# Attention probabilities turned by scaled diagonals instead of the identity

## The chip, the cores and the metric

The kernel runs on one core of a Trainium2 chip. The metric is the device time of one execution, in microseconds (us). Before the change the median of three runs is 783.16 us (782.89 to 786.64).

## The reference, cut to what matters

A block of three parts is computed for 8 sequences of 256 tokens with 256 channels: half a mixture-of-experts feed-forward layer, an attention layer with 16 heads, and the same feed-forward layer again. Each part adds its output to `x`. The change lies in the attention alone:

```
q  = (rms_norm(h @ w_qa.T) @ w_qb.T)      # 16 heads, 128 plain + 64 rotated channels
q_pe = q_pe * cos + rotate_half(q_pe) * sin
scores = einsum('bhqd,bhkd->bhqk', q_full, k_full) * scale
scores = where(causal, -inf, scores)
attn = softmax(scores)                     # exp(s - max) / sum of exp(s - max)
out  = einsum('bhqk,bhkd->bhqd', attn, v)
```

The softmax divides each row (one query) by the sum of its exponentials. `h` is the layer-normalised `x`.

## The kernel before, in words

Each engine has its own instruction stream, written out by hand, and the streams are joined by semaphores. The attention works on one sequence (b, 8 of them) after another, and in each on four groups of four heads (gi): 32 steps, numbered c = 4b + gi. The function `sequence` of each engine holds one sequence's four steps; `pairs` runs sequence 0 by itself, 1 to 6 in a hardware loop of two sequences per turn, and 7 by itself. The weights of queries and keys are folded, so that a query has 64 latent and 64 rotated channels per head.

In step c the order on TensorE (PE) is: the scores of step c, in three units (`scores`, line 875 for unit 0: queries 0 to 127 of four heads against keys 0 to 127; units 1 and 2 with `split3`, lines 463 to 465: queries 128 to 255 of two heads each against all 256 keys); the head outputs of step c-1 (`head_outputs`, lines 898 and 901); the queries of step c+1 (`queries`, tiles j = 0 and 1, into banks B6 and B7); the output projection of step c-1 (`out_projection`); the transposition of query tile 0 (`transpose_queries`, line 859); that of the probabilities of unit 0 (`transpose_probs`, line 890, four blocks of 128x128); that of query tile 1; those of units 1 and 2. Steps with gi = 1, 2, 3 hold some work for the next sequence behind the scores: `transpose_x` (line 827), `down_projections`, `transpose_latents` (line 844).

VectorE (DVE) does, in step c: at gi = 0 `variances` of the next sequence (lines 1589 to 1597); `maxima` of three units (lines 1667, 1668); `reciprocals` of unit 0 (line 1673); `low_outputs` (otl, line 1681 through the helper at 1273), for which the output projection waits; `reciprocals` of unit 1; `rotate_queries` of step c+1 (lines 1653 to 1655, three multiplications for each j, out of the bank with the queries into `qsb` and `rt2`, behind a wait for ScalarE's copy out of the same bank); `reciprocals` of unit 2; `low_queries` (qtl), for which the scores of units 1 and 2 of step c+1 wait; and `normalise` (xn2, line 1602) at the end of gi = 0.

ScalarE (ACT) does the exponentials of the units (line 1174, with the sums of the rows as a by-product), `high_outputs`, `copy_queries` (line 1159) between the exponentials of units 1 and 2, and the copies of what TensorE has turned (`high_queries`, `copy_probs`).

GpSimd (POOL) does in step c: `rstd_of` at gi = 0; `probabilities` of unit 0 (line 1866: the exponentials in `prob` times the reciprocal of their row's sum, 128x512); `rms_of` at gi = 2; `probabilities` of unit 1; `add_rotation` of step c+1 (line 1860, two tiles), for which `transpose_queries` waits; `probabilities` of unit 2; in sequence 0 three tiles of `combine_first` (lines 1873, 1875) in each step, the sums by which the first feed-forward layer is added to `x`. At the end of sequence 0 DVE waits until GpSimd has finished all of these (line 1770), and then begins step 4 with `variances`.

`tr` is `nc.tensor.transpose`: the tile is loaded as weights and the identity is streamed past it; `mm` is `nc.tensor.matmul`.

## Time and profile before

| | |
|---|---|
| median of three runs | 783.16 us |
| profiled execution, its own time | 784.36 us |
| its span, first to last instruction | 782.4 us |
| mean granted TensorE clock | 0.968 |
| PE busy | 699.4 us (89%) |
| DVE busy | 558.0 us (71%) |
| ACT busy | 448.6 us (57%) |
| POOL busy | 359.2 us (46%) |

Busy times are those of the profiled execution, shares are of its span. The time of that execution is 1.96 us above its span: this lies before the first and behind the last instruction. The attention's steps run from about 223 to 593 us of the span.

### The profile page before, as it was taken

The page shows a single profiled execution, that of the slowest core. Times are in us where ns is not written, and L with a number is a line of the kernel's source. Part 1 is how long each engine was busy: PE and PEld are TensorE (multiplying, and loading weights), DVE is VectorE, ACT ScalarE, POOL GpSimd, SP SyncE. Part 2 cuts the span into 40 slices and gives each one's busy share as a digit, 9 for nine tenths or more (in the row PEclk, how much of TensorE's full clock was granted, in tenths as well). Part 3 has the DMA queues.
Part 4 walks back from the last instruction along what each step waited for, and adds up shares of the span by engine and source line. Part 5 has one row for each costly group of instructions (what it writes and reads, how often), then busy time and mean ns, then how long its engine had stood idle before and what let it go on. Part 6 is the DMA issues. An engine that isn't in the chain of part 4 may idle for free.

```text
span 782.4 us, 17218 instructions
## 1 busy us (share of the span) xinstructions
PE 699.4 (89%) x4706; PEld 605.8 (77%) x4706; DVE 558.0 (71%) x1717; ACT 448.6 (57%) x1439; POOL 359.2 (46%) x476
## 2 busy tenths in 40 slices
PE   4999899999769879999999999999997897999991
PEld 2798789888658768778787878878885797999981
DVE  5876777775656867778797787878665854677755
ACT  5534346565337657677776777767675322566640
POOL 2466225455036745434434543543442564355545
PEclk9799999999889999999999999999999999899996
DMA  9533149972402100000000000000003342344437
GB/s 316 226 121 103 58 134 268 283 236 82 149 0 81 42 1 2 1 3 0 0 0 0 0 0 0 0 0 0 1 2 134 146 151 87 99 130 137 120 124 246
DMA packets 40837, 68.14 MB, mean 87 GB/s; under 512 B 10000, under 2 KB 27888, under 8 KB 39472
## 3 DMA queue, kind: packets, MB, share of 16 engines
q1 hardware_dynamic: 33952, 48.15, 20.2%
q0 software_dynamic: 6816, 19.15, 6.5%
q8 instruction: 33, 0.54, 0.3%
q14 instruction: 36, 0.29, 0.1%
HBM read 41.85 MB, written 28.63 MB: 90 GB/s over the span
## 4 chain that ended last, share of the span: by engine, by line
PE 42%; issue 24%; POOL 18%; DVE 10%; DMA 3%; ACT 2%; POOLq 0%; SPq 0%; DVEq 0%; ACTq 0%
PE B L463 10%; PE B L465 8%; PE B L464 8%; POOL prob L1866 8%; POOL xs_d L1804 4%; POOL qsb L1860 3%; PE B L890 2%; PE B L737 2%; PE B L859 2%; DVE nmax L1668 2%; DVE B L1667 1%; PE B L875 1%; DMA yg<-yt_d 1%; PE B L780 1%; PE B L779 1%
## 5 line engine op out<-in xcount | busy, mean ns | idle before, releaser
L1866 POOL TENSOR_TENSOR prob<-prob,rcp 128x512 f32<-128x512 f32 x96 | 98.8, 1040 | 150.7 <-DVE rcp L1673 150.7
L1174 ACT ACTIVATE prob<-B,nmax 128x128 f32<-128x128 f32 (+1 forms) x256 | 106.1, 431 | 34.2 <-DVE nmax L1668 34.2
L1823 POOL DMA_INDIRECT yt_d<-yb,dest x78 | 77.2, 990 | 89.1 <-ACT yb L1106 77.1
L1804 POOL DMA_INDIRECT xs_d<-xn,slot x64 | 66.0, 1031 | 50.7 <-issue 32.3
L1668 DVE TENSOR_REDUCE nmax<-B 128x2 f32<-128x512 f32 (+1 forms) x96 | 66.4, 692 | 3.3
L1273 DVE TENSOR_TENSOR qtl<-B,qth 128x512 fp32r<-128x512 f32 x32 | 22.1, 690 | 62.9 <-ACT qth L1164 62.9
L463 PE MATMUL B<-we_h,rxh 128*128 x156 | 59.1, 379 | 4.9 <-DVE rxl L1273 2.2
L890 PE MATMUL B<-ident,prob 128*128 128x128 f32 x384 | 57.7, 280 | 0.3 <-ACT pt L1182 0.3
L859 PE MATMUL B<-ident,qsb 128*128 128x128 f32 x256 | 40.3, 281 | 16.6 <-POOL qsb L1860 16.5
L1174 ACT ACTIVATION_READ_ACCUMULATOR prob<-B,nmax 128x1 f32 x256 | 55.0, 215 | 0.0
L1093 ACT ACTIVATE rsilu<-B 128x176 f32<-128x176 f32 x78 | 24.8, 317 | 52.0 <-PE B L465 52.0
L1667 DVE TENSOR_TENSOR B<-B,mask 128x256 f32<-128x256 f32 (+1 forms) x96 | 49.4, 515 | 4.2 <-PE B L465 2.2
L465 PE MATMUL B<-we_h,rxl 128*128 x156 | 51.1, 328 | 0.0
L464 PE MATMUL B<-we_l,rxh 128*128 x156 | 51.0, 327 | 0.0
L1860 POOL TENSOR_TENSOR qsb<-qsb,rt 128x256 f32<-128x256 f32 x64 | 46.1, 736 | 8.9 <-DVE rt L1655 8.9
L1273 DVE TENSOR_TENSOR rxl<-B,rxh 128x256 fp32r<-128x256 f32 x78 | 33.1, 425 | 23.6 <-ACT rxh L1086 23.2
L890 PEld LDWEIGHTS B<-ident,prob 128*128 128x128 f32 x384 | 44.6, 144 | 5.0 <-issue 4.1
L1106 ACT ACTIVATE yb<-B,sel 128x256 f32<-128x256 f32 x78 | 37.0, 474 | 19.4 <-PE B L780 17.4
L859 PEld LDWEIGHTS B<-ident,qsb 128*128 128x128 f32 x256 | 29.0, 144 | 23.2 <-issue 23.0
L463 PE MATMUL B<-gs_h,xh 128*128 128x352 f32 x128 | 43.4, 339 | 0.0
L1027 ACT ACTIVATE silu<-B 128x352 f32<-128x352 f32 x32 | 14.9, 464 | 49.4 <-PE B L465 49.4
L464 PE MATMUL B<-gs_l,xh 128*128 128x352 f32 x128 | 42.8, 335 | 0.0
(243 smaller groups left out, 2417.2 us busy)
## 6 DMA issues: line engine op xcount, KB each, us to landing
xs<-xs_d SPq DMA_DIRECT2D x78, 136.0 KB
yg<-yt_d SPq DMA_DIRECT2D x16, 256.0 KB, 4.6
we_raw<-in_we SPq DMA_DIRECT2D x4, 704.0 KB, 9.6
xs_d<-in_padrows SPq DMA_DIRECT2D x16, 136.0 KB, 2.9
keep_d<-web SPq DMA_DIRECT2D x8, 256.0 KB
yg_kv<-yt_d SPq DMA_DIRECT2D x8, 256.0 KB, 2.7
web<-keep_d SPq DMA_DIRECT2D x2, 1024.0 KB, 9.8
out<-x SPq DMA_DIRECT2D x16, 128.0 KB, 3.9
```

The lines of the kernel that those rows point to most:

```text
L463: mm(out_, lh, rh, start=start, stop=False, **kw)
L464: mm(out_, lh, rl, start=False, stop=False, **kw)
L465: return mm(out_, ll, rh, start=False, stop=stop, **kw)
L859: last = tr(B[6 + j][:, h * P:(h + 1) * P], qsb[:, j, h, :], ident[:, :])
L890: last = tr(B[PROB_BANK[u]][:, i * P:(i + 1) * P], prob[:, u, src * P:(src + 1) * P], ident[:, :])
L1174: last = fn(prob[:, u, i * w:(i + 1) * w], B[u][:, i * w:(i + 1) * w], ACT.Exp, bias=nmax[:, u, i:i + 1], accum_out=rsum[:, u, i:i + 1])
L1667: link(V.tensor_tensor(diag, diag, mask[:, :].unsqueeze(1).broadcast_to([P, nh, P]), ALU.add))
L1668: V.tensor_reduce(nmax[:, u, 0:nh], s_, AX.X, ALU.max, negate=True).then_inc(v_m, 1)
L1804: G.indirect_dma_start(out=xs_d[:, :], out_offset=bass.IndirectOffsetOnAxis(slot[:, t, j:j + 1], 0), in_=xn[:, t, :], in_offset=None).then ...
L1823: G.indirect_dma_start(out=yt_d[:, :], out_offset=bass.IndirectOffsetOnAxis(dest[:, s % 4:s % 4 + 1], 0), in_=yb[:, s % NY, :], in_offset= ...
L1860: G.tensor_tensor(qsb[:, j, :, KVL:P], qsb[:, j, :, KVL:P], rt2[:, j, :, :], ALU.add).then_inc(g_q, 1)
L1866: G.tensor_tensor(place, place, rcp[:, u, 0:nh].unsqueeze(2).broadcast_to([P, nh, 512 // nh]), ALU.mult).then_inc(g_n, 1)
```

## The change

Four things are changed.

1. GpSimd no longer multiplies the exponentials. It writes `diag`: for each head of a unit the identity times the reciprocals, a 128x128 matrix with a query's reciprocal on the diagonal (four for unit 0, two each for units 1 and 2). TensorE turns the raw exponentials by a plain product with that matrix in the identity's place: `mm` instead of `tr`.
2. `rotate_queries` of DVE stands ahead of `reciprocals` of unit 1, and waits no more for ScalarE's copy; ScalarE's copy of a tile waits for the rotation of it, and stands behind the exponentials of unit 2. `add_rotation` of GpSimd stands ahead of unit 1.
3. `variances` of the next sequence stands behind `reciprocals` of unit 2 in gi = 0, and GpSimd's `rstd_of` at the end of that step.
4. GpSimd's `rms_of` in gi = 2 stands behind units 0 and 1 and the rotation.

```diff
+        sb("before_diag", [P, 8 * P], c=late)
+        diag = sb("diag", [P, 4 + (NUNIT - 1) * 2, P], c=late)
...
+        DIAG = (0, 4, 6)
...
-                        src = i if u == 0 else 2 * (i % 2) + i // 2
-                        last = tr(B[PROB_BANK[u]][:, i * P:(i + 1) * P], prob[:, u, src * P:(src + 1) * P], ident[:, :])
+                        src, head = (i, i) if u == 0 else (2 * (i % 2) + i // 2, i % 2)
+                        last = mm(B[PROB_BANK[u]][:, i * P:(i + 1) * P], prob[:, u, src * P:(src + 1) * P],
+                                  diag[:, DIAG[u] + head, :], start=True, stop=True)
...
                         act.wait_ge(t_q, 2 * c + j + 1)
+                        act.wait_ge(v_q, 2 * c + j + 1)
...
                         exponentials(c, 1)
+                        exponentials(c, 2)
                         if not end:
                             copy_queries(c + 1)
-                        exponentials(c, 2)
-                        if not end:
                             high_queries(c + 1, 0)
...
                         dve.wait_ge(t_q, 2 * c + j + 1)
-                        dve.wait_ge(a_q, 2 * c + j + 1)
...
-                        if not last:
-                            if gi == 0:
-                                if first:
-                                    dve.wait_ge(v_c, 2 * TPS)
-                                variances(b + 1)
...
-                        reciprocals(c, 1)
                         if not end:
                             rotate_queries(c + 1)
+                        reciprocals(c, 1)
                         reciprocals(c, 2)
+                        if gi == 0 and not last:
+                            if first:
+                                dve.wait_ge(v_c, 2 * TPS)
+                            variances(b + 1)
...
-                def probabilities(c, u):
+                def scales(c, u):
+
                     pool.wait_ge(v_r, 3 * c + u + 1)
                     nh = 4 if u == 0 else 2
-                    place = prob[:, u, :].rearrange("p (h n) -> p h n", h=nh)
-                    G.tensor_tensor(place, place, rcp[:, u, 0:nh].unsqueeze(2).broadcast_to([P, nh, 512 // nh]),
-                                    ALU.mult).then_inc(g_n, 1)
+                    G.tensor_tensor(diag[:, DIAG[u]:DIAG[u] + nh, :], ident[:, :].unsqueeze(1).broadcast_to([P, nh, P]),
+                                    rcp[:, u, 0:nh].unsqueeze(2).broadcast_to([P, nh, P]), ALU.mult).then_inc(g_n, 1)
...
-                        if gi == 0:
-                            if not last:
-                                rstd_of(b + 1)
-                        probabilities(c, 0)
+                        scales(c, 0)
+                        if not (last and gi == NHG - 1):
+                            add_rotation(c + 1)
+                        scales(c, 1)
                         if gi == 2 and not last:
                             rms_of(b + 1)
-                        probabilities(c, 1)
-                        if not (last and gi == NHG - 1):
-                            add_rotation(c + 1)
-                        probabilities(c, 2)
+                        scales(c, 2)
+                        if gi == 0 and not last:
+                            rstd_of(b + 1)
```

## Rows read from the trace of the kernel before

**Rows 1.** Busy time by stretch: all steps, one looped sequence; PE, PEld, DVE, ACT, POOL, clock

```profile
223.00:600.00 377.00, 351.23 (x2400) 288.84 (x2398) 281.59 (x762) 261.65 (x955) 175.99 (x210) 0.99 0.03 7
345.50:391.37 45.87, 44.16 (x305) 36.33 (x303) 35.83 (x100) 33.17 (x122) 20.35 (x24) 1.00 0.00 1
```

**Rows 2.** Waits, whole trace: total us, times, longest us

```profile
POOL prob L1866 <- DVE rcp L1673: 150.7, 32, 7.0
PE B L859 <- POOL qsb L1860: 16.5, 30, 3.9
```

**Rows 3.** Waits, 300 to 530 us of the span

```profile
PE B L859 <- POOL qsb L1860: 8.0, 20, 0.6
```

**Rows 4.** Groups by line and form, count, busy us, mean ns of one

```profile
L890 PE MATMUL B<-ident,prob 128*128 128x128 f32 x384 | 57.7, 280 | 0.3 <-ACT pt L1182 0.3
L875 PE MATMUL B<-kt,qt 128*128 128x128 f32 x256 | 34.5, 278 | 0.0
L1866 POOL TENSOR_TENSOR prob<-prob,rcp 128x512 f32<-128x512 f32 x96 | 98.8, 1040 | 150.7 <-DVE rcp L1673 150.7
L1860 POOL TENSOR_TENSOR qsb<-qsb,rt 128x256 f32<-128x256 f32 x64 | 46.1, 736 | 8.9 <-DVE rt L1655 8.9
```

**Rows 5.** PE in order of time, end of step 10: start us, us, instruction

```profile
354.84 0.28 PE L465 MATMUL B<-wvo_h,otl 128*128 128x256 f32 x1
355.45 0.63 PE L859 MATMUL B<-ident,qsb 128*128 128x128 f32 x4 [0.33 <-POOL qsb L1860]
356.35 0.60 PE L859 MATMUL B<-ident,qsb 128*128 128x128 f32 x4
356.79 1.17 PE L890 MATMUL B<-ident,prob 128*128 128x128 f32 x8
357.80 1.06 PE L875 MATMUL B<-kt,qt 128*128 128x128 f32 x8
358.69 0.38 PE L463 MATMUL B<-th,qth 128*128 128x256 f32 x1
```

**Rows 6.** PE in order of time, next sequence's x in step 13

```profile
381.31 0.66 PE L827 MATMUL B<-ident,xn 128*128 128x128 f32 x4 [0.25 <-DVE xn L1602]
```

**Rows 7.** All engines in order of time, behind the maxima of step 13

```profile
385.99 0.66 DVE L1273 TENSOR_TENSOR otl<-B,oth 128x512 fp32r<-128x512 f32 x1
386.14 2.04 POOL L1866 TENSOR_TENSOR prob<-prob,rcp 128x512 f32<-128x512 f32 x2 [6.91 <-DVE rcp L1673]
386.75 0.42 DVE L1653 TENSOR_TENSOR qsb<-B,cos 128x256 f32<-128x256 f32 x1
387.29 0.28 DVE L1655 TENSOR_TENSOR rt<-B,sin 128x128 f32<-128x128 f32 x1
388.14 1.42 POOL L1860 TENSOR_TENSOR qsb<-qsb,rt 128x256 f32<-128x256 f32 x2
388.09 0.48 ACT L1174 ACTIVATE prob<-B,nmax 128x256 f32<-128x256 f32 x1
388.47 0.28 PE L465 MATMUL B<-wvo_h,otl 128*128 128x256 f32 x1
```

**Rows 8.** Step 0: PE in order of time, then busy time and clock by stretch

```profile
232.54 1.09 PE L859 MATMUL B<-ident,qsb 128*128 128x128 f32 x4 [3.87 <-POOL qsb L1860]
232.00:235.00 3.00, 2.46 (x12) 2.49 (x13) 0.00 (x0) 1.06 (x2) 2.92 (x5) 0.50 0.00 0
```

**Rows 9.** Step 4, the first behind sequence 0, PE and DVE in order of time

```profile
274.04 1.06 PE L875 MATMUL B<-kt,qt 128*128 128x128 f32 x8
278.00 0.75 DVE L1589 BATCH_NORM_STATS2 ast<-x 128x6 f32 x2 [3.35 <-POOL x L1875]
279.32 0.70 DVE L1667 TENSOR_TENSOR B<-B,mask 128x512 f32<-128x512 f32 x1
283.62 0.39 PE L463 MATMUL B<-wvo_h,oth 128*128 128x256 f32 x1 [3.20 <-DVE otl L1273]
```

**Rows 10.** Waits, 223 to 300 us of the span

```profile
PE B L463 <- DVE qtl L1273: 1.7, 2, 1.2
```

## The prediction

> **What bounds the kernel now.** I read the busy time by stretch first. Over the attention's steps PE is busy 351.2 of 377 us, in a looped sequence 44.16 of 45.87 us, with the full clock granted; the next engine, DVE, has 35.83 us there, GpSimd 20.35 [rows 1]. So a step of 45.87 / 4 = 11.47 us is a nearly closed stream of matmuls, and the other engines matter only where PE waits for them. The list of waits says where. Its longest entry, 150.7 us, is GpSimd's wait for the reciprocals [rows 2]: idle time of an engine that is free 56% of a sequence, which costs nothing by itself, though the chain of waits on the page passes through GpSimd. What counts is that PE stands before the transposed query tile 0 for `qsb` of GpSimd, 30 times, 16.5 us in all [rows 2], 20 of them in the looped sequences, 8.0 us [rows 3]. The reason is to be seen in step 13: GpSimd multiplies two units of probabilities (2.04 us from 386.14), and only then, at 388.14, begins the rotation, whose DVE inputs of tile 0 were there at 387.57 [rows 7].
>
> The change therefore trades GpSimd's latency, a little of which is on PE's path, for work of PE, all of which is. I cost the two against each other.
>
> **Part 1, products for transpositions.** There are 384 records of the transposition: 3 units x 4 blocks x 32 steps, one for each block [rows 4]. A true f32 product of the same size is at line 875: 4 a step, 128 in all, but 256 records [rows 4]: TensorE does it in two passes. The mean of a record is 280 and 278 ns, which says nothing of the stream, since neighbours overlap. The starts tell it: eight transpositions from 355.45 to 356.35 take 0.90 us, 0.112 each, with the change from queries to probabilities among them; the four of the queries from 356.35 to 356.79 take 0.110 each. The eight records of line 875 from 357.80 to 358.69 take 0.89 us, 0.111 a record, so 0.2225 a product [rows 5]. A turned block thus costs 0.2225 instead of 0.110 us: 0.1125 x 12 = 1.35 us a step, 1.35 x 32 = 43.2 us. Nothing hides it, PE being the full engine. Bounds: at the least a product in one pass (0), at the most two passes and a pause between kinds of matmul; between lines 890 and 875 I see none (0.134 us of pause falls between the two units in the group of eight: 357.80 - 356.79 - 8 x 0.110; it stays). I take 43.2, with 38 to 48 for passes that pack a little better or worse.
>
> The Trainium skill, page "TensorE: Matmul & The Clock Gate", section "Terms", says that the transposing mode is four times faster for FP32. By that rule a product would cost four transpositions. The row shows two, and a kernel's own row goes before; I keep four as a rival below.
>
> GpSimd's share: unit 0 stays a 128x512 multiplication (1.04 us); units 1 and 2 become 128x256. No such row with both inputs repeated exists; the nearest are 0.736 us (128x256, line 1860) and 1.04 [rows 4]. I take 0.74. GpSimd saves 0.6 us a step, worth nothing by itself.
>
> **Part 2, the order of the rotation.** I replay step 13 with the new order [rows 7]. DVE ends `otl` at 386.65; tile 0 of the rotation (its three multiplications: 387.57 - 386.75 = 0.82 us) ends at about 387.5, tile 1, when its queries are there, at 388.2. GpSimd has finished unit 0's scale (1.04 us) at 387.2, adds tile 0 to 388.2 and tile 1 to 388.95 (0.71 each, half of 1.42). PE's output projection ends at 388.47 + 0.12 = 388.6. Tile 0 is there in time, tile 1 is wanted only at 388.6 + 0.44 + 0.89 = 389.9. The scales of units 1 and 2 end at 389.7 and 390.4, wanted at 390.4 and 391.4. ScalarE now does the second pair of exponentials (each 0.48 us plus its read of the sum) ahead of its copy of the queries: these begin in step 13 at about 386.4 instead of 387.6, end at 387.4, and the copies, which now also wait for DVE, end at 387.9 and 388.6. Behind these waiting copies stand only `high_queries` and `copy_probs`, which wait for PE anyway. So the wait for `qsb` goes, and nothing is late in its place by more than 0.1 us.
>
> What it was worth: an idle time of 0.33 us is a pause of 355.45 - 354.84 - 0.12 = 0.49 us in the stream (0.12 is the spacing of the f32r matmuls ahead, as in a gap-free stretch), 0.16 more, because the end of a matmul is counted as busy [rows 5]. In the loop: 8.0 + 20 x 0.16 = 11.2 us [rows 3]. Outside it, 16.5 - 8.0 - 3.9 (step 0, below) = 4.6, of which I read 1.6 in the preparation before step 0, which the change doesn't touch; 3.0 + 7 x 0.16 = 4.1. Together -15.3 us.
>
> **Part 3, the statistics.** `variances` leaves the head of gi = 0. In the loop this frees DVE 1.3 us ahead of the maxima, where PE does not wait for it: 0. Its consumer, the turned `x` of the next sequence in gi = 1, now waits for `normalise` 0.25 us, 0.41 as a pause [rows 6]; this stands behind `low_queries` in DVE's queue. PE now has 0.9 us more of products between the last query transposition and these, so the pause closes: 6 x 0.41 = -2.5. GpSimd's power for it (0.7 us) then starts behind unit 2's scale, at PE's last products of the step, and `low_queries` is about as late: 0.
>
> Step 0: DVE passes `variances` first and GpSimd two units, and PE stands 3.87 us [rows 8]. Without 1.32 us of statistics (279.32 - 278.00 [rows 9]) and one unit of 1.0 the tile is there 2.3 us sooner: -2.3. The clock was at 0.50 in the stretch behind this pause [rows 8]. If it still falls, 12 products there cost double, +1.35; if it doesn't, transpositions and scores run in half the time, -2. I book -2.0.
>
> Step 4: DVE waits for GpSimd's sums to 278.0, then does `variances`, and the output projection stands 3.20 us for what follows [rows 9]. The maxima begin 5.3 us behind the first score at 274.04. Now GpSimd's sums end about 0.9 us sooner against the scores (PE's products take longer, GpSimd's scales less) and `variances` is gone from there: maxima at 2.8 us, a pause of some 0.7 instead of 3.2: -2.5.
>
> **Part 4.** In gi = 2 `rms_of` (1.0 us) moves behind the rotation and unit 1's scale; `latents` on DVE begins behind `rotate_key` and finds it just done: 0, at worst +0.2 in 7 steps for the scale of unit 2 behind it. In sequence 0 PE waits 1.7 us for qtl [rows 10], DVE being the bound there; of the added products 1.3 us run beside that: -1.3.
>
> **Sum.** 43.2 - 15.3 - 2.5 - 2.0 - 2.5 - 1.3 + 1.0 (small new waits, 0.03 a step) = +20.6 us against the profiled execution's 784.4, its span of 782.4 and 2.0 around it: 805.0. That execution is 1.2 above the median of the runs, so I expect 804.
>
> **Rivals.**
> - *The waits don't go, or come back under another name* (PE for ScalarE's copies, queued behind exponentials and DVE; or for a scale). For it: ScalarE's queue does get a new wait, and margins are 0.1 to 0.7 us in the replay. Against: longer products widen each margin behind the first. If none of the 15.3 + 2.5 is recovered: 804 + 18 = 822.
> - *Faster: the product is no dearer than the transposition.* One place, line 890. For it: a record lasts 278 against 280 ns. If the second pass with the same stationary block ran inside the first's time, Part 1 would be 0 and only the recovered waits count: 804 - 43 = 761. It decides below 0.054 us more a block (20.6 us over 384 blocks). Against it are the 256 records for 128 products, at 0.111 us each without a pause.
> - *Four passes:* if a block took four records' time, 3 x 0.110 x 384 = 126.7 in place of 43.2, 804 + 83 = 887. By the Trainium skill's rule named above it would come out so. Against it: line 875 is the same size and type and shows two.
> - *The edit doesn't do what it says* (if `mm` with such a matrix were still one transposing record): the same as the second, 761; its chance is in that one.
>
> **How the numbers follow.** Forecast 0.80 (797 to 812), waits stay 0.13 (812 to 826), no dearer 0.04, four passes 0.01, anything else 0.02 (a step bound by DVE, where half of Part 1 hides: 785). The range reaches from a product at 38 us in all with 2 us more recovered, 797, to the first rival's lower half, 819. A change below 0.5% (3.9 us) can't be told from none. Slower 0.93, same 0.02, faster 0.05.
>
> **What would show it.** In the new trace: line 890 with 768 records, spaced 0.11 us; a looped sequence of 45.87 + 4 x 1.35 - 11.2 / 5 - 0.4 = 48.6 us, PE busy over 97%; the wait of line 859 for `qsb` under 4 us in all; GpSimd's 128x256 scales at 0.74 us; step 4's wait for otl under 1.5 us. I am wrong if the records stay 384, if their spacing isn't 0.11, or if a new wait of PE of over 5 us in all stands in the list.

## The result, and the profile after

The changed kernel takes 794.16 us (median of 4 runs, 792.19 to 796.72) against 783.02 us (4 runs, 779.36 to 786.64): the ratio is 1.0153, with a 95% interval of 1.0116 to 1.019. It is slower, as forecast, by 11 us and not by 21: 804 is 10 us too high, and 794.16 lies below the low end of the range, 797. The prediction had the direction right and the size wrong.

The profiled execution is compared with that of before, 794.99 against 784.36 us. The step times below are differences between the starts of the scores of unit 0 (line 879 after, 875 before), read in order of time.

| us | before | after | difference |
|---|---|---|---|
| ahead of step 0 | 223.17 | 223.51 | +0.3 |
| step 0 | 13.67 | 10.70 | -3.0 |
| steps 1 to 3 | 37.20 | 39.13 | +1.9 |
| step 4 | 14.22 | 12.38 | -1.8 |
| steps 5 to 27 | 264.46 | 277.87 | +13.4 |
| steps 28 to 31, to the last head outputs | 41.43 | 45.14 | +3.7 |
| behind them | 188.25 | 184.37 | -3.9 |

A second pair of traces (experiments 14 and 15) shows how far single executions can be trusted. The attention comes out alike: 371.40 us before and 385.34 after. Single steps move: step 0 of the kernel before took 13.10 us there instead of 13.67, step 4 15.40 instead of 14.22. The stage ahead of the attention took 223.51 and 221.39 us in two executions of the changed kernel, so its +0.3 says nothing.

First the page after, with its span, PE's row and the queue that loads instructions; the answer to it on the page before is 699.4 us of PE and 36 packets:

```profile
span 793.1 us, 17986 instructions
PE 726.7 (92%) x5090; PEld 644.4 (81%) x5090; DVE 550.3 (69%) x1717; ACT 457.1 (58%) x1439; POOL 334.8 (42%) x476
q14 instruction: 46, 0.38, 0.2%
```

Then the groups by line and form over the attention, after (count, busy us, mean ns of one), answering [rows 4], and PE in order of time at the end of steps 10 and 11, answering [rows 5]:

```profile
L894 PE MATMUL B<-diag,prob 128*128 128x128 f32 x768 | 97.1, 276 | 0.0
L1863 POOL TENSOR_TENSOR qsb<-qsb,rt 128x256 f32<-128x256 f32 x62 | 46.1, 747 | 21.9 <-DVE rt L1659 21.9
L1869 POOL TENSOR_TENSOR diag<-ident,rcp 128x256 f32<-128x256 f32 x64 | 38.2, 612 | 0.2 <-DVE rcp L1677 0.2
...
354.67 0.60 PE L863 MATMUL B<-ident,qsb 128*128 128x128 f32 x4
355.11 1.06 PE L894 MATMUL B<-diag,prob 128*128 128x128 f32 x8
356.00 0.60 PE L863 MATMUL B<-ident,qsb 128*128 128x128 f32 x4
356.44 2.08 PE L894 MATMUL B<-diag,prob 128*128 128x128 f32 x16
358.35 0.50 PE L879 MATMUL B<-kt,qt 128*128 128x128 f32 x3
...
368.45 1.95 PE L894 MATMUL B<-diag,prob 128*128 128x128 f32 x16
370.24 0.83 PE L879 MATMUL B<-kt,qt 128*128 128x128 f32 x6
```

There are 768 records, two for each product, at (356.00 - 355.11) / 8 = 0.111 us: two passes, as read at line 875. The 16 records of units 1 and 2 take 1.91 us in step 10 and 1.79 in step 11. The first holds a pause of 0.13 us like the one that the prediction kept in every step; in three steps of four it is gone. The fourth is gi = 2, where GpSimd now does `rms_of` (`rr`) ahead of the scale of unit 2, and ends this scale at 357.31, when PE wants it:

```profile
355.70 1.01 POOL L1857 TENSOR_TENSOR rr<-mse,mhalf 128x4 f32<-128x4 f32 x1
356.70 0.61 POOL L1869 TENSOR_TENSOR diag<-ident,rcp 128x256 f32<-128x256 f32 x1
```

In experiment 2, whose `rms_of` stands earlier, the group takes 1.79 us in every step from 1 on, with gi = 2 too. So what is left of the pause is the price of part 4, which the prediction booked at nothing and allowed 0.2 us at worst.

PE's waits over the attention, after, answering [rows 2], and its busy time between 300 and 548 us (PE, PEld, DVE, ACT, POOL, then the clock), answering [rows 1]:

```profile
PE B L467 <- DVE otl L1278: 3.4, 4, 1.5
PE B L863 <- ACT qsb L1165: 1.5, 1, 1.5
PE B L863 <- POOL qsb L1863: 0.5, 1, 0.5
...
300.00:548.00 248.00, 246.88 (x1794) 213.77 (x1793) 178.97 (x512) 177.50 (x633) 88.40 (x123) 1.00 0.00 1
```

The wait of PE for GpSimd's `qsb` fell from 16.3 us (16.5 in the whole trace) to 0.5, and this 0.5 lies just ahead of step 0, as 1.4 of the 16.3 do: in the steps it went from 14.9 us to nothing. PE is busy 99.5% of the loop. Nothing there is left to be recovered from waits, so the price of the second pass is paid in full. At the head stands the wait of the output projection for `otl`: 0.74 us in step 4 and 1.5 at the very end, where it stood before too, but also 0.41 and 0.71 us in steps 12 and 20, and nowhere else. Those are the first steps behind the two turns back of the hardware loop.

### The profile page after: what moved, and what is told of

The parts are those of the page before. It is cut to its first block, busy times and chain, and to the rows that moved or that the text cites. A ratio compares the mean times of both kernels' runs of the same rounds, so it can differ in the third digit from the quotient of the medians.

```text
span 793.1 us, 17986 instructions
## 1 busy us (share of the span) xinstructions
PE 726.7 (92%) x5090; PEld 644.4 (81%) x5090; DVE 550.3 (69%) x1717; ACT 457.1 (58%) x1439; POOL 334.8 (42%) x476
## 4 chain that ended last, share of the span: by engine, by line
PE 68%; DVE 11%; issue 8%; POOL 6%; DMA 4%; ACT 2%; SPq 1%; DVEq 0%; POOLq 0%; ACTq 0%
PE B L467 14%; PE B L469 11%; PE B L468 11%; PE B L894 10%; POOL xs_d L1807 4%; PE B L903 3%; PE B L863 3%; PE B L879 3%; DMA yt_d<-yb,dest 2%; PE B L741 2%; PE B L856 2%; PE B L857 2%; PE B L906 1%; DVE B L1671 1%; DVE nmax L1672 1%
## 5 line engine op out<-in xcount | busy, mean ns | idle before, releaser
L1869 POOL TENSOR_TENSOR diag<-ident,rcp 128x256 f32<-128x256 f32 (+1 forms) x96 | 71.4, 755 | 183.7 <-DVE rcp L1677 183.7
L894 PE MATMUL B<-diag,prob 128*128 128x128 f32 x768 | 97.1, 276 | 0.0
L894 PEld LDWEIGHTS B<-diag,prob 128*128 128x128 f32 x768 | 91.3, 192 | 0.4
L1180 ACT ACTIVATION_READ_ACCUMULATOR prob<-B,nmax 128x1 f32 x256 | 57.3, 224 | 0.0
L1032 ACT ACTIVATE silu<-B 128x352 f32<-128x352 f32 x32 | 14.9, 464 | 50.2 <-PE B L469 50.0
L469 PE MATMUL B<-gs_h,xl 128*128 128x352 f32 x128 | 43.2, 337 | 0.0
L467 PEld LDWEIGHTS B<-we_h,rxh 128*128 128x128 f32 x156 | 29.2, 187 | 16.0 <-issue 12.3
## 6 DMA issues: line engine op xcount, KB each, us to landing
web<-keep_d SPq DMA_DIRECT2D x2, 1024.0 KB, 11.3
```

What stands on the lines that cost most here:

```text
L467: mm(out_, lh, rh, start=start, stop=False, **kw)
L469: return mm(out_, ll, rh, start=False, stop=stop, **kw)
L894: last = mm(B[PROB_BANK[u]][:, i * P:(i + 1) * P], prob[:, u, src * P:(src + 1) * P], diag[:, DIAG[u] + head, :], start=True, stop=True)
L1180: last = fn(prob[:, u, i * w:(i + 1) * w], B[u][:, i * w:(i + 1) * w], ACT.Exp, bias=nmax[:, u, i:i + 1], accum_out=rsum[:, u, i:i + 1])
L1869: G.tensor_tensor(diag[:, DIAG[u]:DIAG[u] + nh, :], ident[:, :].unsqueeze(1).broadcast_to([P, nh, P]), rcp[:, u, 0:nh].unsqueeze(2).broadc ...
```

## The experiments

Each is timed against the kernel before on the same chip. "Attention" is the time from the first scores to the last head outputs in the profiled execution: 370.98 us before, 385.22 after.

**1. The second pass alone taken away.** In the changed kernel the raw exponentials are turned by the identity; the division by the sums is so left out of the output.

```diff
-                        last = mm(..., prob[:, u, src * P:(src + 1) * P], diag[:, DIAG[u] + head, :], start=True, stop=True)
+                        last = tr(..., prob[:, u, src * P:(src + 1) * P], ident[:, :])
```

> The changed kernel with the raw exponentials turned by the transposing mode and the identity, as before the change; GpSimd still writes the diagonals and TensorE waits for them, but does not use them, so the division by the sums is left out of the output. What is taken away is the second pass of TensorE alone. Theory A (a product costs two records of 0.111 us, a transposition one, and TensorE is the bound nearly everywhere in the attention): 384 x 0.1125 = 43 us less than the changed kernel's 794.2, less a few us for waits that come back because the shorter blocks no longer cover them: 751 to 756. Rival B (part of the second passes lies beside work of DVE or ScalarE that is the bound in some steps, so the price on the path is well below 43): 760 to 772, with waits of TensorE for DVE or ScalarE of over 8 us in the list.

Measured: 770.57 us, ratio 0.9834 (0.9805 to 0.9864), attention 359.78. The products cost 794.2 - 770.6 = 23.6 us, far below 43.2, and 385.22 - 359.78 = 25.4 us in the attention alone. In the first steps of the last sequence, where nothing waits in either kernel, a step is 9.97 us here and 11.21 with products: 1.24, not 1.35, about 40 us over 32 steps. Most of the 14.6 us between 40 and 25.4 is idle time of PE that comes up when the products are gone: its waits in the attention add up to 18.4 us here and 7.3 in the changed kernel, and each counts some 0.16 us more as a pause [rows 5]. Of the 18.4 us 12.8 are for VectorE and ScalarE, 5.6 for GpSimd. Some 1.6 us of the 14.6 are the steps behind the loop's turns (11.64 and 11.82 us here, against 9.96 for the others with gi = 0), of which more below. So 770.57 lies where Rival B put it, with its sign, and Theory A's 751 to 756 failed: it allowed a few us for the waits that come back. PE's waits between 300 and 530 us in this kernel:

```profile
PE B L894 <- POOL diag L1868: 4.8, 6, 0.8
PE B L467 <- DVE otl L1277: 2.5, 2, 1.3
PE B L831 <- DVE xn L1606: 1.2, 5, 0.2
```

So 40 us is the work that the products add, and 25.4 is what taking it away brings back in the attention.

**2. Products alone, in the old order; 3. the order alone, with the old multiplications.**

```diff
 # 2, on the kernel before: tr -> mm with diag, probabilities -> scales; rotation and statistics where they stood
 # 3, on the changed kernel: mm -> tr with the identity, scales -> probabilities; the order stays the new one
```

> Before, with part 1 alone: diagonals on GpSimd in the place of the multiplications, products in place of the transpositions, the old order everywhere. Theory A: +43 for the products; GpSimd's unit 1 takes 0.3 us less ahead of the rotation, so the wait for qsb shrinks by 0.3 in some 27 steps (-8); a pause of 0.13 us inside the group of units 1 and 2 and one of 0.08 behind the first scores close in three steps of four because TensorE's queue is fuller (-5); 1.5 hides in sequence 0: about 811, range 806 to 818. Rival B (half of the second passes hidden by the waits that are there): 795 to 802.

> The changed kernel's order of DVE, ScalarE and GpSimd (parts 2 to 4) with the old multiplication of the exponentials on GpSimd and the old transpositions. Theory A: the wait for qsb goes, but GpSimd's two last multiplications of 1.04 us now end behind the rotation, at 390.0 and 391.0 in step 13, where TensorE wants them at 389.9 and 390.4, so about 0.6 us of wait a step comes back at the transposition of unit 2; the rest of the gain is in sequence 0 and the next sequence's x: 772 to 779. Rival C (the new order alone recovers all waits): 757 to 764. Rival D (the order is worth nothing, the gain came from the products covering the waits): 781 to 785.

Measured: products alone 797.64 us, ratio 1.0199 (1.0175 to 1.0222), attention 389.75. The order alone 789.01 us, ratio 1.0076 (1.0056 to 1.0096), attention 378.18: it is slower than before, although it removes the wait that it was to remove. 2.3 of these 7.2 us are the steps behind the loop's turns (11.80 and 11.72 us against 10.58 to 10.61, with 46 packets of q14), which experiments 9 to 12 explain; the rest is the order's own. Both miss Theory A: products alone lie in Rival B's range instead, and the order alone is above every range given (785 at most). With the products in place the order is worth 389.75 - 385.22 = 4.5 us. PE's waits between 300 and 530 us in products alone, then in the order alone:

```profile
PE B L863 <- POOL qsb L1865: 1.6, 5, 0.3
```

```profile
PE B L894 <- POOL prob L1868: 11.5, 19, 1.3
PE B L467 <- DVE otl L1277: 1.1, 2, 0.6
```

Two of my bookings don't hold by themselves. The wait for `qsb` (8.0 us there before [rows 3]) shrinks to 1.6 us in the old order too. The scale of unit 1, which stands there ahead of the rotation, takes 0.61 us instead of 1.04, and the waits were of 0.27 to 0.56 us in the loop; whether the longer products helped as well isn't shown. The reordering isn't the only cure. And the new order, with multiplications of 1.04 us a unit, puts units 1 and 2 behind the rotation, where PE waits for them, 19 times, longest in gi = 2, whose steps take 13.48 us instead of 12.30. I had called the shorter scales "worth nothing by itself". With the products left out, the step from experiment 3 to 1 changes GpSimd's instruction alone, and it takes the attention from 378.18 to 359.78 us. The parts are no sum: each decides what the others are worth.

**4. Unit 1's multiplication on VectorE.** To keep the order and pay for no products, the exponentials are multiplied as before, but those of unit 1 by VectorE behind its reciprocals.

```diff
                         reciprocals(c, 2)
+                        weigh(c, 1)      # prob[:, 1] *= rcp, on VectorE
...
-                        probabilities(c, 1)   # GpSimd
```

> As the kernel with the new order alone, but DVE instead of GpSimd multiplies the exponentials of unit 1, behind the reciprocals of unit 2. Theory A: GpSimd then ends unit 2 at 390.0 in step 13, ahead of TensorE's 390.4, DVE ends unit 1 at about 389.1, both in time; DVE has 9.0 of 11.5 us busy a step and takes 0.7 more: all waits gone, 756 to 763, faster than both kernels. Rival E (DVE becomes the bound; low parts of queries or outputs are late): 770 or more, with a wait for qtl or otl of over 8 us.

Measured: 777.3 us, ratio 0.9932 (0.9907 to 0.9957), faster than both, attention 367.16, but far from Theory A's 756 to 763. Its multiplications collide: the row of GpSimd's 128x512 ones (lowest, middle and highest ns), beside it VectorE's own:

```profile
L1879 POOL TENSOR_TENSOR prob<-prob,rcp x64: 1035/1041/1497, 228.7 to 586.7; 128x512 f32<-128x512 f32 x64
...
L1685 DVE TENSOR_TENSOR prob<-prob,rcp 128x512 f32<-128x512 f32 x32 | 39.1, 1220 | 0.0
```

Unit 0's still takes 1.04 us. 24 of unit 2's 32 begin while VectorE's runs and share 0.5 to 0.6 us with it; 23 of these take 1.49 to 1.50 us, one 1.41. In seven steps with gi = 2 `rms_of` stands there instead and takes 1.46 us instead of 1.01, and unit 2's multiplication behind it is back at 1.03. Unit 0's runs beside other work of VectorE (`otl`, the rotation) and stays at 1.04. PE waits 8.9 us for unit 2 in all, and its steps behind the loop's turns were 12.6 and 13.8 us long, against 10.1 in the last sequence. That asked for the next tests.

**5. Statistics first again; 6. statistics late in the kernel before.** Part 3 undone in the changed kernel, and part 3 done alone in the kernel before.

```diff
 # 5, changed kernel, gi = 0: variances ahead of the maxima, rstd_of ahead of scales(c, 0)
 # 6, kernel before, gi = 0: variances behind reciprocals(c, 2), rstd_of behind probabilities(c, 2)
```

> The changed kernel with part 3 undone: variances again at the head of DVE's step gi = 0, GpSimd's power too. Theory F (behind the turn of the hardware loop DVE has to load instructions, and the statistics, which wait for nobody, run meanwhile; without them the first maxima start 1.0 us late): steps 12 and 20, the first behind a turn, fall from 12.0 and 12.3 us to about 11.3, the instruction queue of the page goes from 46 back to 36 packets, while step 0 gets 1.3 us longer or more and step 4 by 1.3: about 794 to 797 in all. Rival G (the late otl in steps 12 and 20 comes from the products or from ScalarE): these steps stay at 12.0 to 12.3.

> The kernel before with part 3 alone. Theory F: step 0 loses 1.3 us and perhaps 2 more if the clock stays up in the shorter pause, step 4 loses about 1.3, and steps 12 and 20 gain 0.5 to 1.5 us because DVE's first instructions behind the turn are late; packets of the instruction queue 46: 778 to 783. Rival G: steps 12 and 20 unchanged at 10.6, 776 to 779.

Measured: 5 takes 802.09 us, ratio 1.0238 (1.0203 to 1.0273), attention 395.32; 6 takes 775.97 us, ratio 0.990 (0.9868 to 0.9931), attention 363.62. So part 3 by itself makes the kernel before 1.0% faster (0.7 to 1.3%), 7.4 us in the attention: in step 0 (13.67 to 10.47 us), in step 4 (14.22 to 12.87), and in the loop, where the steps of gi = 0 go from 10.76 to 10.07. In the changed kernel its absence costs 10.1 us of attention, but 5.6 of these lie behind the turns, 3.2 in step 4 and 1.3 in step 0, and the other steps of gi = 0 stay at 11.21. The steps behind the turns became longer in 5, 15.6 and 14.3 us instead of 12.0 and 12.3, where Theory F said 11.3; and in 6 they have no late start (10.19 and 10.16 us, 36 packets), which Theory F had expected there. The theory that the statistics had covered the late start fell. Both times lie outside their ranges, 6 by less than 0.1 us.

**7. PE kept busy in step 0.** In the kernel before, 14 products into a free bank stand ahead of the wait of step 0; no result uses them.

```diff
+                        if first and gi == 0:
+                            pe.wait_ge(v_aw, 8)
+                            for _ in range(14):
+                                mm(B[5][:, :], th[par][:, 0, 0, :], wq1_h[:, 0:512], start=True, stop=True)
```

> The kernel before with 14 more f32r matmuls of 512 columns, 3.2 us, in TensorE's pause of 3.87 us in step 0, into a bank that holds nothing then; they add no result. Theory H (the clock fell because TensorE stood still, and half the clock cost 2.3 us of transpositions and scores behind the pause): step 0 takes 11.2 to 11.6 us instead of 13.67, the clock stays at 1.00 in 229 to 237. Rival I (the clock there does not depend on the pause): step 0 stays at 13.6 or grows.

Measured: 780.09 us, ratio 0.9976 (0.995 to 1.0002), not told from no change as a whole, but step 0 is 11.72 us instead of 13.67, close to Theory H's 11.2 to 11.6. The stretch of [rows 8] in this kernel, and then in the changed one:

```profile
229.00:232.00 3.00, 2.33 (x20) 1.94 (x19) 0.21 (x2) 1.40 (x3) 3.00 (x5) 1.00 0.00 0
232.00:235.00 3.00, 2.25 (x20) 2.09 (x19) 2.77 (x5) 1.74 (x7) 2.84 (x5) 1.00 0.27 70
```

```profile
230.63 0.63 PE L863 MATMUL B<-ident,qsb 128*128 128x128 f32 x4 [1.54 <-ACT qsb L1165]
...
232.00:235.00 3.00, 3.00 (x30) 3.00 (x28) 1.70 (x3) 2.30 (x6) 2.92 (x5) 1.00 0.00 0
```

The last number but two is the clock: 1.00 (2.4 GHz) in both, where it was 0.50 (1.2 GHz) behind a standstill of 3.87 us before. Extra work for PE made the step 1.95 us shorter; against the second trace of the kernel before, where the step took 13.10 us and the clock fell to 0.50 only 0.6 us behind the end of the standstill, it is 1.4. In the changed kernel the standstill is 1.54 us, and the clock stays up as well.

**8. Unit 1 on VectorE, mended.** GpSimd's `rms_of` of gi = 2 stands behind unit 0, `variances` of every other sequence ahead of the maxima.

```diff
                         probabilities(c, 0)
+                        if gi == 2 and not last:
+                            rms_of(b + 1)
...
+                        if gi == 0 and not last and par == 1:
+                            variances(b + 1)
                         for u in range(NUNIT):
                             maxima(c, u)
```

> The kernel with the new order and unit 1 multiplied on DVE (777.3), with variances back at the head of gi = 0 in those sequences that begin a turn of the loop, and GpSimd's rms_of ahead of the rotation in gi = 2. Theory F: steps 12 and 20 fall from 12.6 and 13.8 to 10.5 or below, gi = 2 steps from 12.92 to 12.3: 8 x 0.6 + 3 x 2.6 = 12 us less, 763 to 769, 2% below the kernel before. Rival G: only the gi = 2 steps gain, 771 to 774.

Measured: 784.65 us, ratio 1.0031 (1.0006 to 1.0057). The steps of gi = 2 fell from 12.92 to 11.93 us, but gi = 3 rose from 10.88 to 11.54, and the steps behind the turns are now 16.2 us, so that neither Theory F (763 to 769) nor Rival G (771 to 774) was met. DVE in order of time at the first turn:

```profile
360.47 0.69 DVE L1281 TENSOR_TENSOR qtl<-B,qth 128x512 fp32r<-128x512 f32 x1 [1.14 <-ACT qth L1173]
363.54 0.43 DVE L1597 BATCH_NORM_STATS2 ast<-x 128x6 f32 x1 [2.37 <-issue]
365.72 0.43 DVE L1597 BATCH_NORM_STATS2 ast<-x 128x6 f32 x1 [1.76 <-issue]
366.29 0.25 DVE L1602 BATCH_NORM_AGGREGATE amv<-ast 128x2 f32<-128x6 f32 x2
```

"issue" says that nothing in the profile held these back: 2.37 and 1.76 us in which VectorE ran no instruction. That, and the packets of q14 (36 or 37 in the kernels that keep the old rotation, 45 to 47 in all with the new), led to Theory I: VectorE's instructions are loaded again at each turn back. In the program as built, with its separate waits and register instructions counted, VectorE's loop begins at instruction 835 and is 310 long before, at 825 and 294 long after the change, at 829 and 302 long with `weigh`.

**9 to 12. The loop moved.** At the head of VectorE's stream, where it waits for its first input, stand 32 or 96 one-column memsets of a tile that nothing reads. They do no work for the result and shift the loop's place in the program. The attention is timed from its own first scores, so what the memsets take ahead of it doesn't count there.

```diff
+            for i in range(32):              # 96 in before_shifted
+                V.memset(spare[:, i:i + 1], 0.0)
```

The changed kernel, 32:

> The changed kernel with 32 one-column memsets of an unused tile at the head of VectorE's stream, where it waits for the first input; they move its loop 32 instructions further on. Theory I: VectorE starts late behind each turn of the hardware loop because its instructions are being loaded again. In the program its loop began at instruction 835 and was 310 long before, and is at 825 and 294 long in the changed kernel; the instruction queue q14 moved 36 packets before and 46 after, 5 more for each of two turns back. With the loop moved on, q14 is back to 34 to 38, VectorE's first instruction behind a turn follows within 0.5 us of its scores, the steps behind a turn (12.0 and 12.3 us) are 11.2 to 11.4, and the time is 794.2 - 1.9 = 792.3. Rival J: the late start comes from the new order (what VectorE and ScalarE have in flight at the turn): steps stay 12.0 and 12.3, q14 at 45 to 47, time 794.

The kernel before, 96:

> The kernel before with 96 such memsets ahead. Theory I: its loop is moved on to the kind of place at which the changed kernel's stood, so q14 rises from 36 to 45 to 48, VectorE starts 1 to 3 us late behind the two turns, the steps there go from 10.6 to 12 or more and the time from 781.6 to 784 to 788. Rival J: nothing moves, 10.6 us a step and 781 to 783.

Experiment 4, 32:

> The order of the change with the exponentials of unit 1 multiplied on VectorE (no products), with 32 such memsets ahead. Theory I: the steps behind the turns were 12.6 and 13.8 us, against 10.1 in the last sequence; they become 10.1 to 10.8, and the time 777.3 - 5 to 6 = 771 to 772, q14 34 to 38. Rival J: 777 as without the memsets.

Experiment 8, 32:

> The same with the statistics of every other sequence ahead of the maxima and the root mean square behind unit 0, with 32 such memsets ahead. Theory I: the steps behind the turns were 16.2 us and become 10.1 to 11.4, because the second part of the late start goes as well as the first; time 784.65 - 10 to 12 = 773 to 775, q14 34 to 38. Rival J: 784 to 785.

| | time | ratio to before (95%) | attention | steps behind the turns | q14 packets |
|---|---|---|---|---|---|
| changed | 794.16 | 1.0153 (1.0116 to 1.019) | 385.22 | 12.01, 12.32 | 46 |
| changed, moved by 32 | 791.18 | 1.014 (1.0077 to 1.0204) | 383.46 | 11.21, 11.21 | 36 |
| before | 783.02 | 1 | 370.98 | 10.61, 10.58 | 36 |
| before, moved by 96 | 790.67 | 1.0108 (1.0071 to 1.0144) | 378.88 | 14.11, 14.15 | 47 |
| unit 1 on VectorE | 777.3 | 0.9932 (0.9907 to 0.9957) | 367.16 | 12.59, 13.75 | 45 |
| the same, moved by 32 | 771.31 | 0.9864 (0.982 to 0.9908) | 361.57 | 10.22, 10.25 | 36 |
| experiment 8 | 784.65 | 1.0031 (1.0006 to 1.0057) | 374.24 | 16.21, 16.25 | 45 |
| the same, moved by 32 | 770.83 | 0.9862 (0.9811 to 0.9912) | 361.86 | 10.21, 10.25 | 36 |

The ratios are to the kernel before on the same chip; its medians there are 780.91 to 783.02 us. DVE behind the first turn in the changed kernel, then in the same moved by 32, with the scores it follows:

```profile
369.32 0.69 DVE L1278 TENSOR_TENSOR qtl<-B,qth 128x512 fp32r<-128x512 f32 x1 [2.90 <-ACT qth L1170]
372.35 0.70 DVE L1671 TENSOR_TENSOR B<-B,mask 128x512 f32<-128x512 f32 x1 [2.34 <-PE B L469]
...
374.56 0.69 DVE L1672 TENSOR_REDUCE nmax<-B 128x2 f32<-128x512 f32 x1 [0.45 <-DVE B L1671]
```

```profile
367.55 1.06 PE L880 MATMUL B<-kt,qt 128*128 128x128 f32 x8
...
366.63 0.69 DVE L1279 TENSOR_TENSOR qtl<-B,qth 128x512 fp32r<-128x512 f32 x1 [2.90 <-ACT qth L1171]
368.64 0.70 DVE L1674 TENSOR_TENSOR B<-B,mask 128x512 f32<-128x512 f32 x1 [1.32 <-PE B L880]
369.38 0.69 DVE L1675 TENSOR_REDUCE nmax<-B 128x4 f32<-128x512 f32 x1
369.99 0.42 DVE L1674 TENSOR_TENSOR B<-B,mask 128x256 f32<-128x256 f32 x1
```

Theory I holds in both directions, on four kernels; Rival J fell in each. The first maxima begin 372.35 - 370.24 = 2.1 us behind their scores in the one, 368.64 - 367.55 = 1.1 in the other; the trace of the first names PE as what ended the wait, and memsets that touch nothing of PE removed half of it. The kernel before can be made 7.9 us longer in its attention by 96 memsets (7.1 of it in the two steps behind the turns, more than the 784 to 788 us expected), and the mended one 12.4 us shorter by 32. In the changed kernel itself the trace shows the 1.8 us, but the medians, 1.0153 and 1.014 times that of before, can't tell the two apart. Which places of the loop are good isn't worked out: two shifts were tried, 32 and 96. The Trainium skill, page "Runtime: NRT & Kernel Launch", section "Instruction fetch mechanics", says that a taken branch to a page no longer held forces a load before the engine can go on; the trace agrees, with some 10 packets of q14 more for the two turns back. A packet here is 0.38 MB / 46 = 8 KB.

**13. `rms_of` last.** Experiment 11 with GpSimd's `rms_of` of gi = 2 behind unit 2.

```diff
-                        if gi == 2 and not last:
-                            rms_of(b + 1)
                         probabilities(c, 2)
+                        if gi == 2 and not last:
+                            rms_of(b + 1)
```

> The order of the change without products, unit 1 multiplied on VectorE, 32 memsets ahead of the loop, and in gi = 2 the root mean square of the next sequence on GpSimd behind unit 2 instead of ahead of it. If only unit 2's late multiplication makes the steps of gi = 2 long (12.9 us, against 11.9 with the root mean square behind unit 0, where gi = 3 then was 11.5 instead of 10.9), they become 11.9 to 12.2 and gi = 3 stays 10.9: 6 x 0.8 = 5 us less than the 771.3 of the same kernel without this, 766. Rival: the latents on VectorE then come late and hold up low_queries; gi = 3 takes what gi = 2 gives, 770 to 772.

Measured: 774.75 us, ratio 0.9919 (0.9893 to 0.9945), attention 363.81, slower than without it. gi = 2 fell to 11.93 us, and gi = 3 rose to 12.2, more than it gave: the rival's mechanism, at a higher price than it said. PE waits for `low_queries` (qtl) in each of them, between 300 and 530 us, where experiment 11 has no such wait:

```profile
PE B L469 <- DVE qtl L1282: 5.0, 5, 1.0
```

**14 and 15. The stage behind the attention.** Both kernels once more, unaltered.

> The changed kernel once more, nothing altered, for its last stage. Behind the last head outputs it took 184.4 us in the profiled execution, with its short stretch of reduced clock 30 to 40 us in; the kernel before took 188.3, with that stretch 70 to 80 us in. If the place of that stretch is a matter of the single execution, this one may show either, 184 to 188. If it goes with the kernel, 184.2 to 184.6 again.

> The kernel before once more, nothing altered. As above: 184 to 188 if it is the single execution, 187.8 to 188.5 if it goes with the kernel.

Measured behind the last head outputs: 184.9 us (184.4 the first time) and 190.0 (188.3). 190.0 lies outside both ranges given for it, but both pairs differ the same way, by 3.9 and 5.1 us in favour of the changed one. The first traces of the two agree within 0.1 us for 36 us; then GpSimd's scatters pause twice, 3.33 and 3.11 us before, 2.15 and 2.14 after. The two pauses before:

```profile
633.97 0.97 POOL L1804 DMA_INDIRECT xs_d<-xn,slot  x1 [3.33 <-issue]
...
654.49 0.97 POOL L1804 DMA_INDIRECT xs_d<-xn,slot  x1 [3.11 <-issue]
```

Behind them PE, before, is busy 7.21 of 10 us and its clock then is 0.66 in the mean of 10 us; after, it is busy 9.11 and stays at 1.00 there, having been at 0.83 in the mean of the 10 us from 638.7, where the kernel before shows 1.00 in this trace at the same place of the stage:

```profile
654.10:664.10 10.00, 7.21 (x59) 6.67 (x56) 4.74 (x10) 1.92 (x4) 4.03 (x6) 1.00 0.22 72
664.10:674.10 10.00, 8.74 (x41) 7.85 (x40) 5.37 (x23) 3.82 (x11) 0.18 (x1) 0.66 0.33 89
```

```profile
668.70:678.70 10.00, 9.11 (x73) 8.38 (x71) 6.17 (x15) 3.06 (x7) 2.50 (x5) 1.00 0.30 89
```

The traces of the other kernels, which share this stage, tie its length to the two pauses. In seven traces both are under 2.7 us, and the stage takes 184.2 to 185.2 us: the changed kernel twice, experiments 2, 3, 5, 9 and 12. In the ten others at least one is over 3.1 us, and it takes 186.9 to 190.0. So the 4 to 5 us go with the pauses, and not with the products, which experiments 3 and 12 don't have. Why the scatters pause less stays open: no instruction there was changed, and it doesn't go with the attention's length, since experiments 12 and 11, whose attentions are within 0.3 us, show 184.7 and 187.6 us.

## Why the prediction missed by 10 us

The main mechanism held: two passes a block, paid in full on PE, and less the waits that go. What failed is the size of terms, nearly all in the same direction. The largest is the stage behind the attention, which the sum put at nothing without a reason: it was 3.9 us shorter. The product was booked at 1.35 us a step and came to 1.25 (3.2 us over 32 steps). The recovered waits were booked at -18.1 us and came to -20.4. Step 0 was booked at -2.0 and was -4.2, step 4 at -2.5 and was -3.1. One term was missing the other way, +1.9 us for the turns of the loop.

In the sum of the prediction, each term as it comes out of the pair of profiled executions; the products' is the price of a step where nothing waits, times 32, and the fourth is what then remains:

| term | booked | measured | |
|---|---|---|---|
| products, 32 steps | +43.2 | +40.0 | 1.35 - 0.75 x 0.134 = 1.25 a step (experiment 1: 1.24) |
| step 0, beside its products | -2.0 | -4.2 | 10.70 - 13.67 - 1.25 |
| step 4, beside its products | -2.5 | -3.1 | 12.38 - 14.22 - 1.25 |
| `qsb`, `xn`, `qtl` waits, small new ones | -18.1 | -20.4 | what is left of +14.2 |
| steps behind the loop's turns | 0 | +1.9 | 12.01 + 12.32 - 2 x 11.21 |
| attention | +20.6 | +14.2 | |
| behind the attention | 0 | -3.9 | |
| ahead of it | 0 | +0.3 | |

- **The second pass** held: 768 records at 0.111 us, so "no dearer" and "four passes" are out. Its price per step was 0.1 us too high, because "it stays" was said of the pause between units 1 and 2.
- **Step 0** failed by its clock. I worked out both cases, -2.3 with the gain of an early tile and 2 more if the clock stays up, and then booked -2.0 between them. The tile came early, the clock stayed at full speed (experiment 7 shows what that is worth: 1.4 to 1.95 us), and both gains were there.
- **The waits** for `qsb` went as said, and a steady sequence is 47.87 us, where I said 48.6: 0.4 of the difference is the product's price, the rest are waits and pauses worth more than I booked. Step 4's wait is 0.74 us (said: about 0.7), but its gain is known to about 1 us only, since the step took 14.22 and 15.40 us in two executions of the kernel before. The first rival, waits under another name, was right in two places: 1.5 us for ScalarE's copy in step 0, and 1.1 us for `otl` behind the turns.
- **What the parts do** I had wrong where it didn't enter the sum: the scales' shortness, booked at nothing, is what lets the new order work (experiments 1 and 3), and part 3 alone is worth more than I gave it, 1.0% in the kernel before, 0.7 us of it in each steady step with gi = 0, where I had said 0.
- **The turn of the loop** was not in the prediction at all. By it 1.9 us of the change's cost are the place of a branch, and not its work.
- **The stage behind** was taken as unchanged, without a word on it. It was shorter in both pairs, by 3.9 and 5.1 us, and goes with the pauses of GpSimd's scatters; what sets these stays open.
- The scales of 128x256 take 0.61 us and not 0.74: a guess by the nearest row, which changed no term of the sum.
- Two figures of the prediction don't follow from its own sum. By it 43.2 - 20.6 = 22.6 us are recovered, so the change breaks even at 22.6 / 384 = 0.059 us more a block, where I divided the net 20.6 us and said 0.054. And the range is given as up to 812, but explained as reaching to 819.

Of the 10 us, 6.4 are the attention's and 3.6 lie around it. The range was too narrow for that: it allowed for errors in the price of the product, and none for the terms at the edges (step 0, the turns, the last stage), each of 2 to 4 us.

A version that beats both came out of it: the change's order and late statistics with plain transpositions, unit 1 multiplied on VectorE, and the loop moved by 32 instructions, 771.3 us; with experiment 8's two edits 770.8, which this measurement can't tell apart. Both are 1.4% faster than the kernel before.

## What to carry to other kernels

When work moves onto the engine that bounds the kernel, its price in full is paid only if the engine's waits are gone; taking it away returned less here than it cost (25.4 of 40 us), since the waits came back. Parts of a change that pass work between the same two engines are costed together, never one by one. And before a difference of 1% in a kernel with a hardware loop is put down to an edit, compare the steps behind the loop's turns and the packets of the instruction queue: an edit elsewhere in the stream can move a branch, and here 32 idle instructions were worth up to 12.4 us, more than the edit.

## What the runs showed of the hardware

- What VectorE's loop costs at a turn back depends on where it lies in the program: in one kernel up to 6.0 us a turn, and nothing when moved by 32 instructions (16.21 against 10.21 us a step). It shows as "issue", or hidden in a wait that names another engine.
- The extra packets were always near 10 for two turns back (45 to 47 against 36), but what they cost differed: 3.1 to 6 us a turn in the three kernels with `variances` at the head of the turn (experiments 5, 8 and 10), 0.8 to 3.6 in the four without (the changed one, 1, 3 and 4).
- Fourteen products that nobody uses made a step 1.4 to 1.95 us shorter: TensorE's clock stayed at 1.00 (2.4 GHz), where it fell to 0.50 (1.2 GHz) without them.
- A 128x512 multiplication on GpSimd that begins while VectorE does one of the same size (1.22 us) and shares 0.6 us with it takes 1.49 us instead of 1.04, and `rms_of` 1.46 instead of 1.01. Beside `otl` and the rotation on VectorE it stays at 1.04.
- The pause of 0.134 us between the groups of units 1 and 2, into different banks, isn't fixed: with 16 records instead of 8 it is gone in three steps of four, and in experiment 2 in all from step 1 on.
- GpSimd's indirect scatters pause by 2.1 to 4.3 us behind the 14th and the 28th of the last stage, in the same code, and its length goes with these pauses (184.2 to 190.0 us).
